# Joint one-hot counts with the first norms inside, and stack rows copied on chip, in a graph attention kernel

## The chip, the cores and the metric

One core of one Trainium2 chip. The metric is the device time of one execution in microseconds (us); a difference is told against the median of three runs of the kernel before. TensorE (PE) multiplies matrices, VectorE (DVE) and ScalarE (ACT) work elementwise, GpSimd (POOL) works elementwise and issues the indirect DMAs, SyncE (SP) issues the others.

## What is computed

N = 1250 nodes of D = 512 features, E = 21250 edges (`src`, `dst`, sorted by `dst`). Part one is four blocks of conditioned layer norm, sparse attention with four heads, a second norm and an MLP:

```python
y = _cond_layer_norm(x, cond, s1_w[i], s1_b[i], b1_w[i], b1_b[i])   # xn * (1 + scale) + bias
scores = jnp.einsum('ehd,ehd->eh', q[src], k[dst])                  # per edge
attn = softmax of scores over the edges of each src
x = x + segment_sum(attn[:, :, None] * v[dst], src) @ wo + bo
x = x + relu(norm2(x) @ m_w1[i] + m_b1[i]) @ m_w2[i] + m_b2[i]
```

`cond` is a small MLP of one number per node: `silu(emb @ f_w1 + f_b1) @ f_w2 + f_b2` with 64 sines and cosines. Part two is a relational graph layer: each edge's source row, times a weight row `w_comp[type] * edge_weight`, summed at `dst` and multiplied with eight bases. A layer norm stands behind each part.

## The kernel before

Attention is done densely, as 1250 x 1250 scores in ten row tiles of 125. An edge that occurs c times must count c times, so a bias `Lb` = ln(c)/SCALE, or -1e30 where there is no edge, is added to the scores. Everything ahead of the four blocks prepares this, and each engine runs its own instruction stream, in the order in which the code is written, with semaphores between them:

- **Edges and table.** The edge lists come in, are transposed into columns of 128 edges ("chunks", 168 with padding) in `ed`, and VectorE works out from each chunk's smallest and largest `dst` which chunks belong to which window of 125 `dst` nodes (lines 1142 to 1180). SyncE carries the chunk minima through DRAM (`chunk_dram`, lines 375 to 380) and the finished table into `tabc` (`tab_in`), from which the engines load loop bounds into registers.
- **cond.** VectorE builds the phases (lines 1119 to 1135), ScalarE takes the sine, TensorE multiplies with `fw1` (`cond_h1`), ScalarE takes the exponential (`cond_e`), VectorE finishes the silu with a reciprocal (`cond_h`, lines 1183 to 1185), TensorE multiplies with `fw2` (`cond_c`), VectorE adds a bias into `ct` (`ct_ready`, line 1187). GpSimd splits `ct` into three bf16 parts `csp` (lines 537 to 541), which SyncE copies into `condS`. The norm's weights `wf` are split likewise into `wsp` by GpSimd (line 532) and go through `stack_dram` to `stack`.
- **Counts.** For each of ten windows and each chunk VectorE writes a one-hot matrix of the sources (`OS`, 1250 wide, line 1198) and one of the destinations (`OD`, 125 wide, line 1199), in four buffers; TensorE multiplies them in ten products of 125 columns. A window has 20 chunks, in five units of four. `bias` (lines 1203 to 1211) makes `Lb` of the counts.
- **First norms.** Ten tiles of `x` are normed, scaled, transposed and split into a high and a low part; then the query and key products (`kq_proj`) and head 0 begin.
- **GpSimd's stream** is, in this order: constants, `wsp`, then it waits for `ct_ready`, `csp`, then a loop of 21 groups that gathers `w_comp` rows by edge type with eight indirect DMAs each and multiplies them into `coef` (lines 545 to 555; needed in part two only), and then, per head, the split of the next head's weights into `w_hi` and `w_lo` (`split_head`, `w_split`). TensorE waits for `w_split` ahead of each head's `kq_proj`, which stands at the end of the head before.

```python
            pool.wait_ge(s["ct_ready"], 1)
...
            with pool.Fori(0, CH // CG) as m:
...
                    pool.indirect_dma_start(cfg[:, j, :], None, A["L1_gnn_w_comp"],
```

## Time and profile before

| | |
|---|---|
| median of three runs | 2568.01 us (2566.67 to 2572.06) |
| the profiled execution | 2567.84 us, span 2566.0 us |
| TensorE / VectorE / ScalarE / GpSimd busy | 2330.8 / 1187.7 / 737.1 / 504.3 us |
| one-hot counts begin | 70.6 us |
| last count matmul, then the last `Lb` | about 267 and 273.6 us |
| first query/key product, first scores of head 0 | 321.6 and 337.9 us |
| head 1's query/key products begin | 399.8 us |

The span is what the profiler sees of the program; 1.8 us of the execution's time lie around it. Times in the rows are counted from the span's start. The stages up to 338 us are the preparation, the sixteen heads and four MLPs follow, and part two ends the program.

### The profile page before, as it was taken

Reading aid. Unit: us, or ns where it says so; the run is one execution under the profiler, and the core shown is the slowest. Engines: PE = TensorE matmul, PEld = TensorE weight load, DVE = VectorE, ACT = ScalarE, POOL = GpSimd, SP = SyncE. Lnnn points to the kernel's source line nnn. Section 1 sums busy time; section 2 is a strip of 40 time slices with the busy share of each in tenths; the row PEclk is TensorE's granted clock in tenths of the full one; section 3 lists DMA queues with packets and bytes.
Section 4 is the critical chain, followed back from the end, with each engine's and each line's share of the span. In section 5 each row is a group of like instructions: output and inputs, shape, how many; then the busy total and the mean of one; then the engine's idle time right before and its main releaser. Section 6 shows DMA issues by size and latency. Waiting matters only on the chain. (4 is left out here: it accounts for less than half of the span.)

```text
span 2566.0 us, 38051 instructions
## 1 busy us (share of the span) xinstructions
PE 2330.8 (91%) x12852; PEld 1797.2 (70%) x12853; DVE 1187.7 (46%) x2524; ACT 737.1 (29%) x1025; POOL 504.3 (20%) x554
## 2 busy tenths in 40 slices
PE   1777499999999999999999999899999969999998
PEld 0667387887658888766888875688886546666664
DVE  7878832333553333455433346433334534445452
ACT  0121143444124444411544431244442120010000
POOL 5555662000000000000000000100000035444440
PEclk9998699999999999999999999999999989999999
DMA  1211010003000000300000030100015144444441
GB/s 24 87 28 33 2 16 13 8 4 112 13 29 14 13 12 0 112 17 26 14 12 12 19 93 21 30 5 12 12 50 169 43 131 137 120 117 130 116 127 41
DMA packets 84558, 126.73 MB, mean 49 GB/s; under 512 B 20233, under 2 KB 45867, under 8 KB 84249
## 3 DMA queue, kind: packets, MB, share of 16 engines
q1 hardware_dynamic: 63033, 71.78, 9.3%
q0 software_dynamic: 21376, 53.14, 7.9%
q8 instruction: 73, 1.20, 0.2%
q14 instruction: 76, 0.62, 0.1%
HBM read 109.10 MB, written 18.08 MB: 50 GB/s over the span
## 5 line engine op out<-in xcount | busy, mean ns | idle before, releaser
L777 PE MATMUL ps<-hbuf 128*125 128x125 bf16 (+2 forms) x5200 | 715.2, 293 | 71.5 <-DVE hbuf L1199 33.2
L777 PEld LDWEIGHTS ps<-hbuf 128*125 128x125 bf16 (+2 forms) x5200 | 633.9, 177 | 183.2 <-issue 83.6
L1306 DVE CUSTOM_DVE_ANT_0 hbuf<-ps,arena 125x1250 f32<-125x1250 f32 x160 | 233.5, 1460 | 372.7 <-PE ps L777 372.7
L680 ACT ACTIVATE hbuf<-hbuf,small 125x1250 f32<-125x1250 f32 x160 | 214.2, 1339 | 346.0 <-DVE small L1311 346.0
L315 POOL CAST w_hi<-hbuf 128x1024 fp32r<-128x1024 f32 (+1 forms) x30 | 24.7, 824 | 1351.1 <-PE ps L777 697.6
L590 POOL DMA_INDIRECT hbuf<-x_dram,idx x200 | 192.9, 965 | 216.7 <-PE ps L777 177.8
L777 PE MATMUL ps<-y_hi,w_hi 128*128 128x500 f32 (+1 forms) x576 | 212.7, 369 | 11.3 <-DVE y_lo L1253 6.1
L692 ACT ACTIVATE hbuf<-ps 125x1250 f32<-125x1250 f32 x160 | 194.6, 1216 | 47.9 <-PE ps L947 47.1
L777 PE MATMUL ps<-y_hi,w_lo 128*128 128x500 f32 (+1 forms) x576 | 204.8, 356 | 0.0
L777 PE MATMUL ps<-y_lo,w_hi 128*128 128x500 f32 (+1 forms) x576 | 204.8, 355 | 0.0
L947 PEld LDWEIGHTS ps<-ident,hbuf 125*125 125x125 f32 x1600 | 196.9, 188 | 6.7
L947 PE MATMUL ps<-ident,hbuf 125*125 125x125 f32 x1600 | 200.4, 272 | 0.0
L550 POOL DMA_INDIRECT cfg<-in_L_gnn_w_comp,cfi x168 | 168.3, 1002 | 64.9 <-issue 47.6
L777 PE MATMUL ps<-arena,hbuf 128*125 128x512 f32 x384 | 180.4, 592 | 0.0
L777 PE MATMUL ps<-hbuf,w 128*128 128x250 f32 x640 | 145.1, 385 | 12.2 <-ACT hbuf L631 12.2
L777 PEld LDWEIGHTS ps<-hbuf,w 128*128 128x128 f32 x640 | 122.9, 195 | 34.8 <-ACT hbuf L631 17.3
L777 PE MATMUL ps<-w,hbuf 128*125 128x512 f32 x320 | 143.9, 592 | 0.0
L777 PE MATMUL ps<-w,arena 128*125 128x512 f32 x320 | 143.9, 592 | 0.0
L1285 DVE SCALAR_TENSOR_TENSOR qk_lo<-ps,bqk,qk_hi 128x500 fp32r<-128x500 f32 (+1 forms) x96 | 57.4, 645 | 180.1 <-ACT qk_hi L665 180.0
L1411 DVE TENSOR_TENSOR hbuf<-hbuf,ps 128x512 f32 x120 | 82.6, 689 | 124.6 <-PE ps L777 110.4
L777 PE MATMUL ps<-qk_lo,qk_hi 128*125 128x512 f32 (+1 forms) x480 | 131.2, 382 | 8.2 <-DVE qk_lo L1285 8.2
L777 PEld LDWEIGHTS ps<-y_hi,w_hi 128*128 128x128 f32 x576 | 109.9, 191 | 30.8 <-DVE y_lo L1253 7.8
(182 smaller groups left out, 2752.1 us busy)
## 6 DMA issues: line engine op xcount, KB each, us to landing
xs<-x_dram SPq DMA_DIRECT2D x4, 2500.0 KB
x_dram<-xs SPq DMA_DIRECT2D x40, 250.0 KB
w<-in_L_gnn_m_w SPq DMA_DIRECT2D x8, 1024.0 KB, 6.4
arena<-in_L_gnn_bases SPq DMA_DIRECT2D x8, 1024.0 KB, 13.6
hbuf<-in_L_gnn_wq SPq DMA_DIRECT2D x16, 256.0 KB
hbuf<-in_L_gnn_wk SPq DMA_DIRECT2D x16, 256.0 KB
hbuf<-in_L_gnn_wv SPq DMA_DIRECT2D x16, 256.0 KB
w<-in_L_gnn_wo SPq DMA_DIRECT2D x4, 1024.0 KB
```

The costliest lines, as they stand in the source:

```text
L315: eng.tensor_copy(w_hi[:, m], wqkv[:, m]).then_inc(s["w_hi"], 1)
L550: pool.indirect_dma_start(cfg[:, j, :], None, A["L1_gnn_w_comp"], bass.IndirectOffsetOnAxis(ap=cfi[:, j:j + 1], axis=0)).then_inc(s["cf_in ...
L590: pool.indirect_dma_start(G[:, r, :], None, x1_dram, bass.IndirectOffsetOnAxis(ap=idx[:, q % 2, r:r + 1], axis=0)).then_inc(s["rg_in%d" % ...
L680: act.activation(S[0:TR, t % 2], S[0:TR, t % 2], ACT.Exp, bias=nmx[:, t:t + 1], scale=SCALE, accum_out=den[:, t:t + 1]).then_inc(s["exped" ...
L692: act.activation(PT[0:TR, q % 2, :, u * TR:(u + 1) * TR], ps_t3[0:TR, :, 0:TR], ACT.Copy).then_inc(s["pt_ready"], 1)
L777: return pe.matmul(o_, l_, r_, start=start, stop=stop)
L947: last = pe.transpose(ps_t3[0:TR, k, 0:TR], S[0:TR, t % 2, k * TR:(k + 1) * TR], ident[0:TR, 0:TR])
L1285: last = dve.scalar_tensor_tensor(qk_lo[:, m, c], src, bqk[:, m:m + 1], qk_hi[:, m, c].bitcast(F32), ALU.add, ALU.subtract)
L1306: dve.tensor_tensor_reduce(out=S[0:TR, t % 2], in0=ps_s[0:TR, 0:N], in1=Lb[:, t, :], scale=1.0, scalar=-3.0e38, op0=ALU.add, op1=ALU.max, ...
L1411: dve.tensor_tensor(to, to, bank(j % 4).rearrange("p (r n) -> p r n", n=WD), ALU.add).then_inc(s["rg_acc"], 1)
```

## The change

Five things change, all ahead of head 0.

1. The one-hot matrices. An edge gets one key, 2048 * (its `dst` window) + 125 * (its `src` window) + its `dst` row, and `OS` (1250 wide) is the one-hot of this key; the second matrix `OA` (125 wide) is the one-hot of the `src` row. A chunk then takes three products of 500, 500 and 250 columns instead of ten of 125. Of a unit's four `OA`, ScalarE makes two (`Abs`, `Abs`, then one `Relu(1 - |.|)`) and VectorE two in one instruction. The counts start at -0.5 (`fill`), and `bias` is one instruction, behind three of ScalarE (`log_counts`).
2. The norms of the ten tiles go into the window loop: in window w stand `bias(w-1)`, then the low part of tile w-3, the norm of tile w-2 and the statistics of tile w-1. Tiles 8 and 9 remain behind the loop. Some query/key products move between these.
3. The window table comes ahead of the `cond` phases on VectorE. The reciprocal of `cond` stands behind window 0's one-hots and `ct` behind window 1's; ScalarE's exponential stands behind its window 0, and TensorE's product with `fw2` ahead of its window 1.
4. `wf` is loaded from ScalarE's queue and split by ScalarE (casts) and VectorE (differences), no longer by GpSimd.
5. Block 0's `stack` rows are copied on chip by six DMAs. The thirty `stack_dram` writes go out six at a time between the loads of `x` tiles.

The core of the diff, with the engine's name ahead of each part:

```diff
@@ SyncE
-            sp.wait_ge(s["memset_done"], 2)
-            for i in range(NB):
...
-                        load(wf[i * KS:i * KS + CD, c], A["L0_gnn_" + w][i], s["wf_in"])
-                    load(wf[i * KS + CD:i * KS + KS, c], A["L0_gnn_" + b][i:i + 1], s["wf_in"])
-
             sp.wait_ge(s["chunk_mm"], 1)
             for m in range(2):
...
+            sp.wait_ge(s["wsp_ready"], 1)
+            for g, b in enumerate(WEIGHT_PART):
+                sp.dma_start(stack[g * KS:(g + 1) * KS, 4:6, :].rearrange("r k d -> r (k d)"), wsp[0:KS, b, 0:2 * D]
+                             ).then_inc(s["stack0_in"], 16)
+            sp.wait_ge(s["cond_h"], 1)
+            for t in range(3):
+                sp.dma_start(xt[:, t], x_r[:, t, :]).then_inc(s["xt_in%d" % t], 16)
             sp.wait_ge(s["csp_ready"], 1)
             for g, a in enumerate(COND_PART):
                 sp.dma_start(condS[g * KS:(g + 1) * KS, :], csp[:, a, :]).then_inc(s["condS_in"], 16)
...
             head_weights(0, 0, 0)
+            for t in range(NT):
+                sp.dma_start(x_dram[t * TR:(t + 1) * TR, :], A["x"][t * TR:(t + 1) * TR, :]
+                             ).then_inc(s["x_out%d" % (t % 4)], 16)
+            for t in range(3, NT):
+                sp.wait_ge(s["y_ready"], t - 2)
+                sp.dma_start(xt[:, t % 3], x_r[:, t, :]).then_inc(s["xt_in%d" % (t % 3)], 16)
+                for g, b, i in writes[6 * (t - 3):6 * (t - 2)]:
...
+                    sp.dma_start(stack_dram[g * KS:(g + 1) * KS, 6 * i:6 * i + k, :].rearrange("r k d -> r (k d)"),
+                                 wsp[ii * KS:(ii + 1) * KS, b, 0:k * D]).then_inc(s["wstack_out"], 16)
...
@@ GpSimd
-            pool.wait_ge(s["wf_in"], 16 * NB * 10)
-            for a in range(3):
-                ch(pool.tensor_copy(wsp[:, a], wf))
-                if a < 2:
-                    ch(pool.tensor_tensor(wf, wf, wsp[:, a], ALU.subtract))
-            pool.sem_inc(s["wsp_ready"], 1)
 
             pool.wait_ge(s["ct_ready"], 1)
...
@@ ScalarE
+            for a in range(3):
+                if a:
+                    act.wait_ge(s["wsp_sub"], a)
+                act.activation(wsp[:, a], wf, ACT.Copy).then_inc(s["wsp_cast"], 1)
...
+            def src_onehots(w):
...
+                with act.Fori(0, nu) as k_:
+                    act.wait_ge(s["a_ready"], u0 + k_ + 1)
+                    for j in range(CA):
+                        c = nc.s_assert_within(first + CU * k_ + j, 0, CHP - 1)
+                        act.activation(AD[:, j, 0:TR], iota16[:, 0:TR], ACT.Abs, bias=enegr[:, ds(c, 1)]
+                                       ).then_inc(s["a_abs"], 1)
+                    act.wait_ge(s["a_abs"], CA * u0 + CA * k_ + CA)
+                    act.wait_ge(s["oh_used"], CU * u0 + CU * k_ + CA)
+                    act.activation(OA[:, 0:CA, 0:TR], AD[:, 0:CA, 0:TR], ACT.Relu, bias=one, scale=-1.0
+                                   ).then_inc(s["a_ready"], 1)
...
+                act.wait_ge(s["cnt_done"], w + 1)
+                act.wait_ge(s["dve_cnt"], w + 1)
+                act.activation(lnt[:, b], counts(w), ACT.Relu, bias=mhalf[0:TR]).then_inc(s["cnt_relu"], 1)
+                act.wait_ge(s["cnt_relu"], w + 3)
+                act.activation(lnt[:, b], lnt[:, b], ACT.Ln, bias=one[0:TR]).then_inc(s["cnt_log"], 1)
+                act.wait_ge(s["cnt_log"], w + 1)
+                act.activation(lnt[:, b], lnt[:, b], ACT.Copy, scale=1.0 / SCALE).then_inc(s["cnt_ln"], 1)
...
+            for w in range(CW):
+                src_onehots(w)
+                if w == 0:
+                    act.wait_ge(s["cond_h1"], 1)
+                    act.activation(ez, ps_t[0:CD, 0:N], ACT.Exp, bias=nb1, scale=-1.0).then_inc(s["cond_e"], 1)
+                    log_counts(0)
+                if w == 1:
+                    first_std(0)
+                if w >= 2:
+                    log_counts(w - 1)
+                if w >= 3:
+                    first_lnT(w - 3)
+                if w >= 2:
+                    first_std(w - 1)
...
@@ TensorE
+            pe.wait_ge(s["tab_in"], 16)
+            for w in range(CW):
...
+                if w == 1:
+                    pe.wait_ge(s["cond_h"], 1)
+                    for c0, cn in CHUNKS:
+                        last = mm(ps_t[0:CD, c0:c0 + cn], fw2, hh[:, c0:c0 + cn])
+                    last.then_inc(s["cond_c"], 1)
+                if w == 2:
+                    pe.wait_ge(s["ct_ready"], 1)
+                if w >= 3:
+                    first_transposed(w - 3)
+                if w != 2:
+                    pe.wait_ge(s["cnt_relu"], 3 if w == 1 else w + 1)
+                    pe.wait_ge(s["dve_cnt"], 3 if w == 1 else w + 1)
+                for b in range(3):
+                    fill(bank(b0 + b)[0:TR], True, False)
+                with pe.Fori(0, nu) as k_:
+                    for j in range(CU):
+                        pe.wait_ge(s["oh_ready"], CU * u0 + CU * k_ + j + 1)
+                        if j == 0:
+                            pe.wait_ge(s["a_ready"], u0 + k_ + 2)
+                        for b in range(3):
+                            tn = min(4, NT - 4 * b)
+                            last = mm(bank(b0 + b)[0:TR].rearrange("p (t c) -> p t c", c=P)[:, 0:tn, 0:TR],
+                                      OA[:, j, 0:TR],
+                                      OS[:, j, 4 * b * TR:(4 * b + tn) * TR].rearrange("p (t c) -> p t c", c=TR),
+                                      False, False)
+                        last.then_inc(s["oh_used"], 1)
+                for b in range(3):
+                    last = fill(bank(b0 + b)[0:TR], False, True)
+                last.then_inc(s["cnt_done"], 1)
...
@@ VectorE
+            windows_table()
+            split_further("wsp_cast", "wsp_sub", 0, wf, wf, wsp[:, 0])
+            split_further("wsp_cast", "wsp_sub", 1, wf, wf, wsp[:, 1])
             dve.wait_ge(s["cond_in"], 80)
...
             def onehots(w):
...
                 with dve.Fori(0, nu) as k_:
                     for j in range(CU):
                         c = nc.s_assert_within(first + CU * k_ + j, 0, CHP - 1)
+                        if j == CA:
+                            dve.wait_ge(s["oh_used"], CU * u0 + CU * k_ + CU)
+                            c2 = nc.s_assert_within(first + CU * k_ + CA, 0, CHP - CU + CA)
+                            dve.tensor_tensor(OA[:, CA:CU, 0:TR],
+                                              iota16[:, 0:TR].unsqueeze(1).broadcast_to([P, CU - CA, TR]),
+                                              erow_of[:, ds(c2, CU - CA)].unsqueeze(2).broadcast_to([P, CU - CA, TR]),
+                                              ALU.is_equal)
                         dve.wait_ge(s["oh_used"], CU * u0 + CU * k_ + j + 1)
-                        dve.tensor_scalar(OS[:, j, :], iota16[:, 0:N], ed[:, 0, ds(c, 1)], None, ALU.is_equal)
-                        dve.tensor_scalar(OD[:, j, 0:TR], iota16[:, ds(w * TR, TR)], ed[:, 1, ds(c, 1)], None,
+                        dve.tensor_scalar(OS[:, j, :], iota16[:, 0:N], ekey[:, ds(c, 1)], -WSTEP * w, ALU.subtract,
                                           ALU.is_equal).then_inc(s["oh_ready"], 1)
 
-            def bias(w, b):
-
-                Lw = Lb[:, :, ds(w * TR, TR)]
-                dve.wait_ge(s["cnt_relu"], w + 3)
-                dve.tensor_scalar(Lw, counts(b), 0.5, NEG, ALU.is_lt, ALU.mult).then_inc(s["cnt_neg"], 1)
+            def bias(w):
+
                 dve.wait_ge(s["cnt_ln"], w + 1)
-                dve.wait_ge(s["cnt_neg"], w + 3)
...
+            for w in range(CW):
+                onehots(w)
+                if w == 0:
+                    dve.wait_ge(s["cond_e"], 1)
+                    ch(dve.tensor_scalar(ez, ez, 1.0, None, ALU.add))
+                    ch(dve.reciprocal(ez, ez))
+                    dve.scalar_tensor_tensor(hh, ps_t[0:CD, 0:N], fb1, ez, ALU.add, ALU.mult).then_inc(s["cond_h"], 1)
+                    bias(0)
+                if w == 1:
+                    dve.wait_ge(s["cond_c"], 1)
+                    dve.tensor_scalar(ct[0:CD], ps_t[0:CD, 0:N], fb2, None, ALU.add).then_inc(s["ct_ready"], 1)
+                    first_stats(0)
+                if w >= 2:
+                    bias(w - 1)
+                    if w >= 3:
+                        first_low(w - 3)
+                    first_norm(w - 2)
+                    first_stats(w - 1)
+            bias(CW - 1)
+            dve.wait_ge(s["wstack_out"], 16 * len(WEIGHT_PART) * (NB + 1))
             split_weights(dve, 0, slice(0, 2), "wqk_in", 64)
             split_weights(dve, 0, slice(2, 3), "wv_in", 32)
-            dve.wait_ge(s["x_in"], 16)
-            for n in range(NT):
```

VectorE's stream before, from the silu of `cond` (L1183 to L1185) and `ct` (L1187) to the first one-hots; a TENSOR_LOAD reads one loop bound of the table:

```order
L1183 TENSOR_SCALAR arena<-arena 16x1250 [waits dve_pro,cond_e]
L1184 RECIPROCAL arena<-arena 16x1250 [waits dve_pro]
L1185 SCALAR_TENSOR_TENSOR arena<-ps,w,arena 16x1250 [waits dve_pro]
L1187 TENSOR_SCALAR arena<-ps,w 16x1250 [waits cond_c]
L1191 TENSOR_LOAD tabc [waits tab_in]
L1191 ISA x2
L1192 TENSOR_LOAD tabc
L1192 ISA x2
```

And now, at the end of window 0's unit of one-hots (L1302) and what follows:

```order
L1302 TENSOR_SCALAR hbuf<-iota,hbuf 128x1250
L1291 REGISTER_ALU
L1291 COMPARE_AND_BRANCH
L1379 TENSOR_SCALAR arena<-arena 16x1250 [waits cond_e]
L1380 RECIPROCAL arena<-arena 16x1250 [waits dve_pro]
L1381 SCALAR_TENSOR_TENSOR arena<-ps,w,arena 16x1250 [waits dve_pro]
L1308 SCALAR_TENSOR_TENSOR arena<-ps,hbuf 125x10x125 [waits cnt_ln]
```

and at the end of window 1's:

```order
L1302 TENSOR_SCALAR hbuf<-iota,hbuf 128x1250
L1291 REGISTER_ALU
L1291 COMPARE_AND_BRANCH
L1385 TENSOR_SCALAR arena<-ps,w 16x1250 [waits cond_c]
L1314 BN_STATS small<-arena 125x6 [waits xt_in0]
```

What moved: the silu (now L1379 to L1381) stands behind the whole one-hot loop of window 0, and `ct` (now L1385) behind that of window 1; before, both stood ahead of every one-hot.

TensorE's stream before, from the table's small product to the wait ahead of the counts:

```order
L777 MATMUL ps<-tc_,w 10x1 [waits win_count]
L777 MATMUL ps<-tc_,w 10x1
L777 MATMUL ps<-arena,w 16x512 [waits cond_h]
L777 MATMUL ps<-arena,w 16x512
L777 MATMUL ps<-arena,w 16x226
L807 UNCONDITIONAL_BRANCH [waits ct_ready,tab_in]
L807 ISA
L810 TENSOR_LOAD tabc
```

and now, from the close of window 0's counts (three `fill`s) to the opening of window 1's:

```order
L843 MATMUL ps<-zeros,small 125x512 x3
L341 TENSOR_LOAD tabc
L341 ISA x2
L341 TENSOR_LOAD tabc
L341 ISA x2
L843 MATMUL ps<-arena,w 16x512 [waits cond_h]
L843 MATMUL ps<-arena,w 16x512
L843 MATMUL ps<-arena,w 16x226
L843 MATMUL ps<-small 125x512 [waits dve_cnt,cnt_relu]
L843 MATMUL ps<-small 125x512 x2
```

What moved: the product with `fw2` (16x512, 16x512, 16x226, `cond_h`) has a whole window of counts ahead of it.

GpSimd's stream before, where it waits for `ct_ready`:

```order
L534 TENSOR_TENSOR xs<-xs,w 68x3072 [waits pool_pro]
L532 CAST w<-xs 68x3072 [waits pool_pro]
L534 TENSOR_TENSOR xs<-xs,w 68x3072 [waits pool_pro]
L532 CAST w<-xs 68x3072 [waits pool_pro]
L539 CAST arena<-arena 17x1250 [waits pool_pro,ct_ready]
L541 TENSOR_TENSOR arena<-arena 17x1250 [waits pool_pro]
L539 CAST arena<-arena 17x1250 [waits pool_pro]
L541 TENSOR_TENSOR arena<-arena 17x1250 [waits pool_pro]
L539 CAST arena<-arena 17x1250 [waits pool_pro]
L545 UNCONDITIONAL_BRANCH [waits pool_pro,edge_cols]
L545 ISA
L546 COPY cfi<-ed 128x8
```

and now:

```order
L536 IOTA w 32x1 [waits pool_pro]
L537 IOTA w 32x1 [waits pool_pro]
L543 CAST arena<-arena 17x1250 [waits pool_pro,ct_ready]
L545 TENSOR_TENSOR arena<-arena 17x1250 [waits pool_pro]
L543 CAST arena<-arena 17x1250 [waits pool_pro]
L545 TENSOR_TENSOR arena<-arena 17x1250 [waits pool_pro]
L543 CAST arena<-arena 17x1250 [waits pool_pro]
L549 UNCONDITIONAL_BRANCH [waits pool_pro,edge_cols]
L549 ISA
L550 COPY cfi<-ed 128x8
L551 REGISTER_ALU
L554 DMA cfg<-in_L_gnn_w_comp,cfi 128x8 [waits cf_idx]
```

What moved: the three casts and two differences of `wf` (68x3072) are gone; the wait for `ct_ready`, the `cond` parts and the gather loop follow each other as before.

## Rows read from the trace of the kernel before

**Rows 1.** Busy time by stage: start:end, length, engines (instructions), clock, DMA share, GB/s.
```profile
70.00:270.00 200.00, 156.68 (x2060) 143.31 (x2060) 163.83 (x418) 36.15 (x28) 113.82 (x124) 0.90 0.18 48
270.00:338.00 68.00, 35.97 (x133) 25.11 (x134) 43.70 (x81) 13.16 (x27) 41.46 (x48) 0.60 0.05 3
338.00:395.00 57.00, 55.06 (x326) 48.60 (x324) 23.08 (x59) 30.49 (x39) 34.24 (x42) 1.00 0.12 18
```

**Rows 2.** Waits of TensorE, 330 to 560 us: total, times, longest.
```profile
PE ps L777 <- POOL w_lo L318: 4.7, 1, 4.7
```

**Rows 3.** Timeline, end of the first head: start, duration, [idle before].
```profile
393.90 1.25 PE L947 MATMUL ps<-ident,hbuf 125*125 125x125 f32 x10
...
395.04 0.29 POOL L554 TENSOR_TENSOR coef<-cfg,ed 128x64 f32 x1 [2.37 <-DMA cfg<-in_L_gnn_w_comp,cfi]
...
397.43 2.34 POOL L318 TENSOR_TENSOR w_lo<-hbuf,w_hi 128x1024 fp32r<-128x1024 f32 x1 [0.19 <-POOL w_hi L315]
...
399.82 0.79 PE L777 MATMUL ps<-y_hi,w_hi 128*128 128x500 f32 x1 [4.67 <-POOL w_lo L318]
```

**Rows 4.** Timeline of GpSimd: the `cond` parts, then the table gather's groups.
```profile
69.35 1.22 POOL L539 CAST arena<-arena 17x1250 bf16<-17x1250 f32 x1 [23.08 <-DVE arena L1187]
...
79.96 0.19 POOL L546 CAST cfi<-ed 128x8 int32 x1 [0.37 <-POOL arena L539]
...
130.78 0.30 POOL L554 TENSOR_TENSOR coef<-cfg,ed 128x64 f32 x1 [4.51 <-DMA cfg<-in_L_gnn_w_comp,cfi]
...
229.04 0.99 POOL L546 CAST cfi<-ed 128x8 int32 x1 [0.48 <-POOL coef L554]
...
329.50 0.19 POOL L546 CAST cfi<-ed 128x8 int32 x1 [0.49 <-POOL coef L554]
...
368.87 0.19 POOL L546 CAST cfi<-ed 128x8 int32 x1 [0.48 <-POOL coef L554]
...
381.93 0.19 POOL L546 CAST cfi<-ed 128x8 int32 x1 [0.49 <-POOL coef L554]
```

**Rows 5.** Timeline of VectorE, 15 to 75 us.
```profile
17.50 0.86 DVE L1122 TENSOR_SCALAR arena<-arena,w 64x1250 f32<-64x1250 f32 x1
...
20.98 6.86 DVE L1131 SCALAR_TENSOR_TENSOR arena<-arena 64x1250 f32<-64x1250 f32 x3
27.87 6.48 DVE L1132 TENSOR_SCALAR arena<-arena,w 64x1250 f32<-64x1250 f32 x1
...
38.46 5.10 DVE L1146 TENSOR_SCALAR hbuf<-hbuf,tc_ 10x168 f32<-10x168 f32 x1
43.60 2.85 DVE L1147 SCALAR_TENSOR_TENSOR hbuf<-hbuf,tc_ 10x168 f32<-10x168 f32 x1
...
53.01 0.80 DVE L1183 TENSOR_SCALAR arena<-arena 16x1250 f32<-16x1250 f32 x1 [0.16 <-DVE tci L1179]
...
67.78 1.51 DVE L1187 TENSOR_SCALAR arena<-ps,w 16x1250 f32<-16x1250 f32 x1 [4.44 <-PE ps L777]
```

**Rows 6.** Timeline of SyncE's queue, 20 to 60 us.
```profile
22.51 0.79 SPq L375 DMA_DIRECT2D chunk_dram<-cmm  x2
29.67 0.83 SPq L379 DMA_DIRECT2D hbuf<-chunk_dram  x2
```

**Rows 7.** Timelines of TensorE and ScalarE around the `cond` products.
```profile
63.40 4.34 PE L777 MATMUL ps<-arena,w 16*16 16x512 f32 x6 [11.04 <-DVE arena L1185]
...
43.59 1.29 ACT L641 ACTIVATE arena<-ps,w 16x1250 f32<-16x1250 f32 x1 [3.16 <-PE ps L777]
```

**Rows 8.** Groups of instructions of the count stage, 70 to 270 us; timeline row.
```profile
L1198 DVE TENSOR_SCALAR hbuf<-iota,ed 128x1250 bf16<-128x1250 f16 x200 | 110.4, 552 | 35.9 <-issue 31.6 <-PE ps L777 3.5
...
L1199 DVE TENSOR_SCALAR hbuf<-iota,ed 128x125 bf16 (+1 forms) x200 | 62.5, 312 | 0.0
...
L1209 DVE SCALAR_TENSOR_TENSOR arena<-hbuf,arena 125x1250 f32 (+1 forms) x9 | 13.2, 1464 | 0.9
...
132.51 0.57 DVE L1198 TENSOR_SCALAR hbuf<-iota,ed 128x1250 bf16<-128x1250 f16 x1 [3.41 <-issue]
```

More of the change, by code:

```diff
@@ L638, in _ @@
             act.wait_ge(s["cond_emb"], 1)
             act.activation(emb, ph, ACT.Sin).then_inc(s["cond_emb"], 1)
-            act.wait_ge(s["cond_h1"], 1)
-            act.activation(ez, ps_s[0:CD, 0:N], ACT.Exp, bias=nb1, scale=-1.0).then_inc(s["cond_e"], 1)
             act.sem_inc(s["cnt_relu"], 2)
-            with act.Fori(0, CW // 2) as wp:
-                for b in range(2):
-                    w = 2 * wp + b
-                    act.wait_ge(s["cnt_done"], w + 1)
-                    act.wait_ge(s["dve_cnt"], w + 1)
-                    act.activation(lnt[:, b], counts(b), ACT.Relu, bias=mone[0:TR]).then_inc(s["cnt_relu"], 1)
-                    act.wait_ge(s["cnt_relu"], w + 3)
-                    act.activation(lnt[:, b], lnt[:, b], ACT.Ln, bias=one[0:TR]).then_inc(s["cnt_ln"], 1)
@@ L658, in _ @@
+            log_counts(CW - 1)
+            for n in range(CW - 3, NT):
+                first_lnT(n)
+                if CW - 1 <= n + 1 < NT:
+                    first_std(n + 1)
             with act.Fori(0, NB) as i:
@@ L882, in kq_proj @@
                 last.then_inc(s["proj"], 1)
+            for n in range(CW - 3, NT):
+                first_transposed(n)
+                if n + 1 < NT:
+                    first_cond(n + 1)
+                    if n == CW - 3:
+                        pe.wait_ge(s["w_split"], 1)
+                        pe.wait_ge(s["dve_cnt"], CW + 2)
+                    kq_piece(0, n - CW + 3)
+            kq_piece(1, 0)
+            kq_piece(1, 1)
             pe.wait_ge(s["y_low"], NT)
-            for n in range(2):
-                kq_proj(0, n)
+            kq_piece(0, 2).then_inc(s["proj"], 2)
+            kq_piece(1, 2).then_inc(s["proj"], 1)
             with pe.Fori(0, NB) as i:
@@ L1207, in bias @@
                 dve.wait_ge(s["cnt_ln"], w + 1)
-                dve.wait_ge(s["cnt_neg"], w + 3)
-                dve.scalar_tensor_tensor(Lw, lnt[:, b], 1.0 / SCALE, Lw, ALU.mult, ALU.add
-                                         ).then_inc(s["dve_cnt"], 1)
-                dve.wait_ge(s["dve_cnt"], w + 3)
-            onehots(0)
-            with dve.Fori(0, CW // 2 - 1) as wp:
-                for b in range(2):
-                    onehots(2 * wp + b + 1)
-                    bias(2 * wp + b, b)
@@ L1219, in _ @@
[L1219 to L1233 removed]
+                dve.scalar_tensor_tensor(Lb[:, :, w * TR:(w + 1) * TR], counts(w), BIG, lnt[:, w % 2],
+                                         ALU.mult, ALU.min).then_inc(s["dve_cnt"], 1)
```

328 lines of the change are left out of this document (173 added, 155 removed).

## The prediction

> **What bounds the kernel now.** I read the busy time by stage first. The 200 us of counts and the 68 us behind them keep TensorE busy for 156.7 and 36.0 us only, the second at a mean granted clock of 0.60; head 0 (338 to 395 us) keeps it busy for 55.1 of 57 us [rows 1]. So the preparation looks as if time could be won there, and the change aims at it. The second view, TensorE's waits behind the preparation, says otherwise: one wait of 4.7 us for GpSimd's `w_lo` [rows 2]. The timeline shows the place: TensorE ends head 0's last transposes at 395.15 and starts head 1's query/key products at 399.82, right after GpSimd's difference of 397.43 + 2.34 = 399.77 [rows 3]. GpSimd came to that split only when the last group of its table gather was done, at 395.33 [rows 3]. The third view is therefore GpSimd's own: it waited 23.1 us for `ct` (line 1187), began the `cond` parts at 69.35, the gather at 79.96, and went without a pause to 395.33 [rows 4]. The end of the program thus hangs on this chain: `ct_ready`, 10.6 us of `cond` parts, 21 groups, 4.4 us of split, head 1. Head 0 and all preparation lie beside it, with 4.7 us to spare. From head 1 on, program and order are the same in both kernels.
>
> **Step 1: where `ct_ready` goes.** Before: 67.78 + 1.51 = 69.3 us [rows 5]. Now:
>
> - Window table. The chunk minima are known at about 12 us; SyncE came to them at 22.51, behind the `wf` loads, which now stand on another queue. The way out to DRAM took 29.67 - 22.51 = 7.2 us [rows 6]; for the way back I take 6 (between 0 and the 8.8 us to 38.46 [rows 5, 6]). So VectorE begins near 26. The table took 38.46 to 53.01, 14.6 us, with 5.10 and 2.85 us for two instructions on 168 elements [rows 5], while GpSimd worked on `wf`. Without that neighbour I take some 7.7 us in all: 34.
> - Splits of `wf`. Two differences of 3072 columns on VectorE, scaled from 1.46 us for 1250 [rows 8], are 2 x 3.4, and a ScalarE cast between them, scaled from 1.29 for 1250 [rows 7], 3.1: 9.9 us, to 44.
> - `cond` phases. From 20.98 to 38.46 they took 17.5 us, among it 6.48 for an instruction like the one of 0.86 at 17.50 [rows 5]; three at 1.46, two at 0.86 and small ones are 6.7, and the four ahead of them 3.5: to 54. The sine (1.25, as long as the exponential) and the product with `fw1` (4.3, as that with `fw2` [rows 7]) end near 60, and TensorE starts window 0 near 61. This is some 10 us earlier than before.
> - Window 0. VectorE's 163.8 busy us less nine pairs for the bias (26) are 0.69 us a chunk for `OS` and `OD` [rows 1, 8]; with `OS` alone at 0.55 [rows 8] and half of the `OA` on ScalarE it is between 0.5 and 0.69. TensorE streams the same 1250 columns a chunk as before, 156.7/200 = 0.78 us at the clocks of that stage [rows 1]; fewer, longer products bring this to between 0.5 and 0.78, more while the clock is low. I take 12.5 us a window, nearest to the upper rows since each window begins after a pause: VectorE is done at about 73.
> - The silu. ScalarE's exponential with a table load, 2.6 us (1.29 each, [rows 7]); VectorE 53.01 to 63.40, 10.4 [rows 5, 7], TensorE 4.3 [rows 7]: 90.
> - Window 1, another 12.5 less what VectorE writes ahead, near 101, and `ct` 1.5 [rows 5]: **102.5**. That is 33 us later than before. Both ends for the unknown pieces: 93 (windows of 9, table at 31) and 108 (windows of 15).
>
> Nothing hides this: behind `ct` on GpSimd stands the whole gather, and behind the gather the split for head 1. The moves of `wf` away from GpSimd save nothing there, since it sat idle for 23.1 us ahead of `ct` anyway [rows 4].
>
> **Step 2: the pace of the gather.** Nine groups from 79.96 to 229.04 took 16.6 us each, with 4.51 us for the last landing while SyncE's DRAM writes were out; seven to 329.50 took 14.4 each; in head 0 they take 13.06 (368.87 to 381.93) [rows 4]. The writes are the same in number, so I leave nine groups slow. Of the rest, the preparation now holds five, which I put between 14.4 and 13.1, at 13.75; seven run in head 0 or while TensorE waits, the last in 13.4 as before (381.93 to 395.33 [rows 3, 4]). From 102.5 + 10.6 = 113.1: + 149.1 + 68.8 + 6 x 13.1 + 13.4 = 422.7; split 4.4: 427.1. Against 399.8 that is **+27.3 us**. Bounds for the pace: 0 (the 21 groups as before) to -12 (the slow ones at 15.5, all others at 13.06).
>
> A rule bears on the slow groups. The Trainium skill, DMA: Bandwidth & Descriptors, section SWDGE vs HWDGE vs iDMA, says that the descriptor rings which GpSimd writes lie in SBUF state from which VectorE locks it out in its two-port modes. By that rule the 1.3 us between 14.4 and 13.06 belong to VectorE's wide `tensor_scalar`s, and 200 of them in place of 400 over a longer stretch would take all five middle groups to 13.06, for a sum of +24. The rows agree in direction and do not separate this from the norms' load.
>
> **Step 3: does head 0 decide instead?** VectorE's busy work of both stages (207 us [rows 1]) falls by one bias instruction and the `OD`s to some 165, but it now stands in ten windows, each with a wait for the loop bounds (3.4 us [rows 8]) and one for ScalarE, which takes up the logarithms of the window before only after its own one-hots (two passes of 1.3, a table load of 1.3 and the new scaling, 1.2: about 4.8 us). From 56: 165 + 28 + 43 + the 15 us of the silu chain + some 20 for tiles 8 and 9, the last products and TensorE's slow starts gives head 0 at about 330, between 305 and 350, against 338 before. It ends 57 us later [rows 1], near 387, and TensorE then waits 40 us for `w_split`. Only a head 0 start after 370 would push the end out further. What the preparation gains or loses is inside this wait; the pause costs the clock no more than before, since the products at 399.82 already started slow (0.79 us for the first [rows 3]).
>
> **Sum.** The profiled execution's 2567.84 + 27.3 = 2595.1; the median is 0.2 us above it, so 2595.
>
> **Rivals.**
>
> - *Faster: the gather catches up.* Its pace is set by its neighbours (16.6, 14.4, 13.06 [rows 4]). If all 21 groups ran at 13.06, they would take 274 us and end at 387, the split at 392, and head 1's products would start when head 0 ends: with head 0 at 330 or earlier, 392 against 399.8, so 2560. It decides if the mean group is below 13.2 us (a gain of over 5 us). Against it: the writes that went with 4.51 us landings are all still there. 5%.
> - *`ct` comes much earlier than I think* (windows of 9 us, table at 31): 93 + the same chain with -6 for the pace, +18: 2586. For it: VectorE's 0.55 per `OS`. This is inside my forecast's range.
> - *Hidden after all*: `ct` at 93 and the pace at -20 would be +4, no change; 3%.
> - *Head 0 decides*: windows of over 29 us, because ScalarE's small instructions or its waits take more than 1 us a chunk; head 0 at 380 ends at 437, 2606 or more. For it: eight semaphore and three ScalarE instructions per unit that no row prices; against it: 20 chunks x 0.6 us leave it room. 7%.
>
> **How the numbers follow.** My forecast (GpSimd's chain decides, +15 to +40) has 85%; the rivals 5, 3 and 7%. Time 2595; the range for 8 in 10 is 2581 to 2608: +13 is the early `ct` with -10 of pace, +40 the late one with no help, or head 0 deciding narrowly. About 0.2% (5 us) is what a measurement can tell. Slower 0.91 (85 + 6), same 0.04, faster 0.05.
>
> **What would show it.** Right: GpSimd's wait for `ct` grows from 23 us to about 85, its first gather group starts near 113; 21 groups take 300 to 315 us; TensorE's longest wait is one of 30 to 50 us for `w_lo` ahead of head 1, and from there the rest of the program is as long as before (2566.0 - 399.8 = 2166 us). The counts start ten us earlier, with half of VectorE's wide instructions. Wrong: a wait for `w_lo` of under 10 us, a `ct` before 90, or gather groups near 13 us in the count windows; or any other stage behind 430 us that differs by more than a few us.

## The result, and the profile after

The changed kernel takes **2594.5 us** (median of 4 runs, 2592.1 to 2602.3) against 2568.5 us before: 1.05% longer, the ratio 1.0105 with a 95% interval of 1.008 to 1.013. The prediction was 2595, between 2581 and 2608. The profiled execution is the longest of the four, 2602.3 us with a span of 2600.5.

TensorE's waits behind the preparation (60 to 620 us, the line of [rows 2]), then the end of head 0, as in [rows 3]:

```profile
PE ps L843 <- POOL w_lo L330: 28.6, 1, 28.6
```

```profile
399.82 1.25 PE L1033 MATMUL ps<-ident,hbuf 125*125 125x125 f32 x10
...
424.86 0.29 POOL L558 TENSOR_TENSOR coef<-cfg,ed 128x64 f32 x1 [2.36 <-DMA cfg<-in_L_gnn_w_comp,cfi]
...
427.25 2.34 POOL L330 TENSOR_TENSOR w_lo<-hbuf,w_hi 128x1024 fp32r<-128x1024 f32 x1 [0.19 <-POOL w_hi L327]
...
429.64 0.78 PE L843 MATMUL ps<-y_hi,w_hi 128*128 128x500 f32 x1 [28.58 <-POOL w_lo L330]
```

TensorE is done with head 0 at 401.07 and gets head 1's low weights at 429.6, 29.8 us later than before. GpSimd came to them late because it began late; the rows that answer to [rows 4] and, behind them, those that answer to [rows 5, 7]:

```profile
105.20 1.22 POOL L543 CAST arena<-arena 17x1250 bf16<-17x1250 f32 x1 [90.77 <-DVE arena L1385]
...
114.94 0.48 POOL L550 CAST cfi<-ed 128x8 int32 x1 [0.37 <-POOL arena L543]
...
259.41 0.29 POOL L558 TENSOR_TENSOR coef<-cfg,ed 128x64 f32 x1 [3.83 <-DMA cfg<-in_L_gnn_w_comp,cfi]
...
329.25 0.29 POOL L558 TENSOR_TENSOR coef<-cfg,ed 128x64 f32 x1 [2.41 <-DMA cfg<-in_L_gnn_w_comp,cfi]
```

```profile
27.26 0.14 DVE L1199 CAST tc_<-tci 10x1 f32<-10x1 int32 x1 [7.13 <-DMA clo<-chunk_dram]
...
35.05 3.35 DVE L1264 TENSOR_TENSOR xs<-xs,w 68x3072 f32<-68x3072 f32 x1
41.24 3.35 DVE L1264 TENSOR_TENSOR xs<-xs,w 68x3072 f32<-68x3072 f32 x1 [2.83 <-ACT w L660]
...
61.70 13.29 PE L843 MATMUL ps<-hbuf 128*125 128x500 bf16 x60
...
84.69 4.34 PE L843 MATMUL ps<-arena,w 16*16 16x512 f32 x6 [9.05 <-DVE arena L1381]
...
103.64 1.50 DVE L1385 TENSOR_SCALAR arena<-ps,w 16x1250 f32<-16x1250 f32 x1
```

And the stages, columns as in [rows 1]: the counts, what follows to the first scores of head 0, head 0, and the wait.

```profile
70.00:270.00 200.00, 140.37 (x552) 78.22 (x551) 139.77 (x247) 97.72 (x164) 94.02 (x103) 0.78 0.16 45
270.00:344.00 74.00, 47.63 (x209) 31.40 (x207) 42.54 (x80) 35.01 (x52) 44.76 (x52) 0.79 0.07 6
344.00:401.00 57.00, 55.06 (x325) 48.84 (x325) 23.62 (x60) 28.89 (x37) 33.81 (x43) 1.00 0.11 17
401.00:430.00 29.00, 0.42 (x2) 0.36 (x2) 0.00 (x0) 1.22 (x1) 18.76 (x21) 0.57 0.06 2
```

The 200 us of the first line hold all ten windows of the kernel before, but only some eight of the changed one: its counts run from 61.70 to 305 us, and in that stretch TensorE is busy for 176.0 us (155.1 from 70.6 to 267.5 us before), VectorE for 170.1 (161.4) and ScalarE for 120.5 (35.3), at a granted clock of 0.79 (0.90). The norms, which stood behind the counts before, are inside these sums, and TensorE's is longer by its lower clock. The preparation did not get shorter: head 0's scores begin at 344.5 us, 337.9 before. The windows now follow each other at some 25 us, 20.2 before. One of them shows why:

```profile
224.94 1.28 ACT L685 ACTIVATE hbuf<-ps,small 125x1250 f32<-125x1250 f32 x1
...
226.34 1.00 DVE L1302 TENSOR_SCALAR hbuf<-iota,hbuf 128x1250 bf16<-128x1250 f16 x2
...
228.91 1.24 ACT L689 ACTIVATE hbuf<-hbuf 125x1250 f32<-125x1250 f32 x1
230.06 0.57 ACT L639 ACTIVATE y_hi<-ps 128x500 fp32r<-128x500 f32 x1
230.18 1.46 DVE L1308 SCALAR_TENSOR_TENSOR arena<-ps,hbuf 125x1250 f32<-125x1250 f32 x1 [2.85 <-ACT hbuf L689]
...
231.56 0.67 DVE L1347 TENSOR_TENSOR y_lo<-ps,y_hi 128x500 fp32r<-128x500 f32 x1
...
232.28 1.11 PE L843 MATMUL ps<-stack,condS 102*125 102x512 bf16 x2 [3.41 <-DVE y_lo L1347]
...
238.38 1.08 DVE L1302 TENSOR_SCALAR hbuf<-iota,hbuf 128x1250 bf16<-128x1250 f16 x2 [2.53 <-issue]
```

ScalarE begins the logarithm of the last counts when its own one-hots are done (224.94). VectorE, done with its one-hots at 227.3, waits 2.85 us for it, since the bias stands first; the low part of `y`, the product with `condS` (TensorE waits 3.41 us) and the norm stand behind the bias. From the last one-hot to the next window's first it is 11.0 us. TensorE's clock falls to its lower level (1.2 GHz) about when that wait ends: it is granted at 0.50 from 232 to 244.4 us, that is, through the next window's first unit.

### The profile page after: what moved, and what is told of

Its sections match the earlier page's. It is cut to its first block and busy times, and to the rows that moved or that the text cites. A ratio compares the mean times of both kernels' runs of the same rounds, so it can differ in the third digit from the quotient of the medians.

```text
span 2600.5 us, 35801 instructions
## 1 busy us (share of the span) xinstructions
PE 2338.8 (90%) x11452; PEld 1751.8 (67%) x11452; DVE 1151.3 (44%) x2373; ACT 830.3 (32%) x1198; POOL 479.5 (18%) x552
## 5 line engine op out<-in xcount | busy, mean ns | idle before, releaser
L843 PE MATMUL ps<-hbuf 125*128 125x250 f32 (+2 forms) x3800 | 715.4, 337 | 63.6 <-DMA hbuf<-x_dram,idx 22.5
L843 PEld LDWEIGHTS ps<-hbuf 125*128 125x128 f32 (+2 forms) x3800 | 581.4, 187 | 228.6 <-issue 102.2
L843 PE MATMUL ps<-y_hi,w_hi 128*128 128x500 f32 (+1 forms) x576 | 214.2, 372 | 32.6 <-POOL w_lo L330 28.6
```

The source lines that it names most:

```text
L843: return pe.matmul(o_, l_, r_, start=start, stop=stop)
```

## The experiments

In the table: the median, the ratio to the kernel before on the same chip with its interval, and from each profile the start of head 0's scores, the start of head 1's products, and the span behind that start. One profiled execution each. Where two runs are compared by their medians, one or two tenths of a per cent can lie in the chips: the kernel before took 2568.3 to 2571.9 us beside the experiments.

| run | median us | ratio (95%) | head 0 | head 1 | behind it |
|---|---|---|---|---|---|
| before | 2568.5 | | 337.9 | 399.8 | 2166.2 |
| changed | 2594.5 | 1.0105 (1.008-1.013) | 344.5 | 429.6 | 2170.9 |
| e1_gather_late | 2607.1 | 1.0140 (1.012-1.016) | 339.5 | 440.7 | 2167.9 |
| e2_before_gather_in_blocks | 2564.1 | 0.9975 (0.9965-0.9984) | 337.6 | 394.6 | 2168.2 |
| e3_after_gather_in_blocks | 2568.3 | 0.9998 (0.9986-1.0009) | 345.8 | 402.1 | 2161.8 |
| e4_cond_first | 2581.7 | 1.0044 (1.003-1.006) | 359.2 | 417.0 | 2167.6 |
| e5b_bias_behind_only | 2598.9 | 1.0110 (1.009-1.0125) | 317.5 | 426.9 | 2171.4 |
| e5_bias_behind_norms | 2538.4 | 0.9879 (0.986-0.989) | 315.5 | 371.8 | 2167.0 |
| e6_norms_behind_counts | 2627.6 | 1.0226 (1.021-1.024) | 400.3 | 458.0 | 2167.8 |
| e6b_writes_early | 2546.0 | 0.9902 (0.989-0.992) | 317.7 | 376.8 | 2169.6 |
| e7_one_onehot_on_scalar | 2574.6 | 1.0024 (1.0015-1.003) | 347.3 | 405.2 | 2165.2 |
| e8_zero_products | 2526.0 | 0.9830 (0.981-0.985) | 302.4 | 361.5 | 2169.3 |

The last column moves by 10 us at most and not with the median, so every run is told by when head 1 starts.

**Does GpSimd's late start alone make it slower?** In the kernel before, the gather loop waits for one thing more:

```diff
             pool.wait_ge(s["edge_cols"], 1)
+            pool.wait_ge(s["dve_cnt"], 4)
             with pool.Fori(0, CH // CG) as m:
```

> The kernel before, with nothing moved but one wait: GpSimd does not begin the 21 gather groups at 79.96 us but when VectorE has done the bias of window 1 (its counter at 4), which is near 110 us, about thirty us later. Theory (GpSimd's one chain decides: gather, then the split of head 1's weights): the split ends near 427 to 430 us instead of 399.8, TensorE waits for w_lo ahead of head 1 for 31 to 35 us instead of 4.7, and the kernel takes 27 to 31 us longer than before, 2595 to 2600 us. Rival (the 26 us of the change come from the preparation itself or from a slower TensorE, and the gather's start is beside it): the time stays within 5 us of before. A start that is thirty us later could also meet the quicker pace of the groups sooner (later groups lie beside less of VectorE's and ScalarE's work): then fewer than 27 us.

Window 1's bias came at 127.6 us and not near 110, so the gather started at 129.31, 49.3 us late instead of thirty. The kernel takes 37 us longer, with the old preparation in place:

```profile
PE ps L778 <- POOL w_lo L318: 44.0, 1, 44.0
```

Direction and place are as the theory has them; wait and time lie above its ranges, since the start is later than planned. The 49.3 us became 40.9 at head 1: the last groups lie in the quick stretches, and 21 of them took 306.9 us here, 315.4 before.

**And with the gather out of the chain?** Both kernels got the same move of the loop, seven groups (`GB`) in each of the blocks 0 to 2:

```diff
-            with pool.Fori(0, CH // CG) as m:
...
             with pool.Fori(0, NB) as i:
...
                 with pool.If(i < NB - 1):
+                    with pool.Fori(0, GB) as r:
+                        m = nc.s_assert_within(i * GB + r, 0, CH // CG - 1)
...
                     pool.wait_ge(s["w1_ps"], NP * (i + 1))
```

> The kernel before with the gather loop moved out of the preparation: seven of the 21 groups in each of the blocks 0 to 2, where GpSimd waits 231 us for the MLP's matmuls. Theory: head 1's weights are split long before they are wanted, the wait of 4.7 us goes, and the kernel takes 2561 to 2565 us. If the gather's DMAs and GpSimd's port also held the preparation up, head 0 begins earlier than 337.9 us and the gain is larger, up to some 20 us. Rival (the gather in the blocks collides with the weights' loads of the MLP or with VectorE): no gain, or a loss of some us spread over blocks 0 to 2.

> The changed kernel with the same move of the gather loop into blocks 0 to 2. Theory (all of the slowdown is the late end of GpSimd's chain, and the joint counts with the first norms inside are worth nothing or up to minus 7 us by themselves): TensorE's wait of 28.6 us for w_lo ahead of head 1 goes, and the time is 2563 to 2572 us, equal to the kernel before with the same move or up to 7 us above it, since head 0 began at 344.9 us and not at 337.9. Rival 1 (the changed preparation is slowed by the gather beside it): head 0 begins well before 337.9 us, near 320 to 330, and the time is 2548 to 2558 us, clearly below the other. Rival 2 (something of the change costs time behind head 1 as well): above 2575 us.

The kernel before gains 5.7 us against 2569.8 on the same chip, about its 4.7 us wait; its head 1 starts 5.2 us earlier. The changed kernel gains 26.2 us by the medians, and its head 1 starts 27.5 us earlier: TensorE goes from head 0 into head 1 without a pause.

```profile
401.08 1.25 PE L1036 MATMUL ps<-ident,hbuf 125*125 125x125 f32 x10
402.09 0.48 PE L846 MATMUL ps<-y_hi,w_hi 128*128 128x500 f32 x1
```

Head 0 starts at 345.8 without the gather beside it and at 344.5 with it (337.6 and 337.9 in the kernel before), so the gather does not hold the preparation up. What is left of the change is a preparation 8 us longer.

**`ct` back ahead of the windows.** On top of the changed kernel, the end of the `cond` chain goes ahead of window 0; VectorE's part is shown, and ScalarE's exponential and TensorE's product with `fw2` move alike:

```diff
+            dve.wait_ge(s["cond_e"], 1)
...
+            dve.wait_ge(s["cond_c"], 1)
+            dve.tensor_scalar(ct[0:CD], ps_t[0:CD, 0:N], fb2, None, ALU.add).then_inc(s["ct_ready"], 1)
             for w in range(CW):
                 onehots(w)
```

> The changed kernel with only the end of the condition chain put back ahead of window 0 on all three engines (Exp on ScalarE, silu and the bias of ct on VectorE, the product with fw2 on TensorE); joint counts and norms stay as they are. Theory (26 us of the slowdown are ct_ready at 105.1 us instead of 69.3): ct is ready near 78, the gather begins near 88, GpSimd's chain ends near 403 us, head 0 ends near 406 since window 0 begins some 10 us later and TensorE waits for the exponential's chain, and the time is 2568 to 2576 us. Rival (ct is late but the pace of the gather makes up for it, or the end of the preparation decides): less than 10 us gained over the changed kernel, above 2585 us.

12.8 us gained, and a time between the ranges of theory and rival. GpSimd did its part: `ct` at 77.6, `w_lo` split at 407.8. But head 0 ended at 417 and now decided. Its scores start 14.7 us later than in the changed kernel. Window 0's products begin 17.9 us later (79.62 against 61.70), since the whole end of the chain stands ahead of them, where the theory allowed 10; and its one-hots ran beside GpSimd's `cond` parts (77.7 to 87.4 us), so that the window's products took 21.5 us, not 13.3:

```profile
78.93 3.30 DVE L1301 TENSOR_SCALAR hbuf<-iota,hbuf 128x1250 bf16<-128x1250 f16 x2 [1.29 <-issue]
...
79.62 1.31 PE L843 MATMUL ps<-hbuf 128*125 128x500 bf16 x3 [2.06 <-DVE hbuf L1301]
...
83.50 5.16 DVE L1301 TENSOR_SCALAR hbuf<-iota,hbuf 128x1250 bf16<-128x1250 f16 x4
...
89.73 2.22 DVE L1301 TENSOR_SCALAR hbuf<-iota,hbuf 128x1250 bf16<-128x1250 f16 x4
```

Two take 3.30 us where they take 1.00 elsewhere (226.34 above), four 5.16 where they take 2.03 to 2.2. This is not a cost of the moved chain alone: in the changed kernel the same parts of GpSimd (105.2 to 114.6 us) meet window 2, where two take 2.36 us and four 2.87. The Trainium skill, SBUF — State Buffer, section SBUF: two separate sides, has the two engines share one port pair that one of them holds alone; the trace agrees, by these times.

**The order of bias and norms.** The norms stay inside the windows; only their place against the bias changes:

```diff
@@ VectorE
                 if w >= 2:
-                    bias(w - 1)
                     if w >= 3:
                         first_low(w - 3)
                     first_norm(w - 2)
                     first_stats(w - 1)
+                    bias(w - 1)
@@ ScalarE
-                if w >= 2:
-                    log_counts(w - 1)
                 if w >= 3:
                     first_lnT(w - 3)
                 if w >= 2:
+                    log_counts(w - 1)
                     first_std(w - 1)
```

> The changed kernel with the gather loop in blocks 0 to 2 (the run e3_after_gather_in_blocks), and in each window the bias of the last counts behind the norm and the statistics on VectorE; on ScalarE the copy of the transposed norm goes ahead of the logarithm. It undoes the second half of the change. Theory (between two windows' one-hots VectorE waits 2.7 us for ScalarE's logarithm chain, which begins only when ScalarE's one-hots are done, and TensorE waits 3.3 us for y_lo behind that): low part and norm run under the logarithm, a window gets 1.5 to 2.5 us shorter, eight windows 12 to 20 us, and the time is 2548 to 2557 us against 2568 of that run. Rival (the wait only moves: the norm then waits as long for the condition's product or the square root's table load, and the bias comes as late as before): within 3 us of it, 2565 to 2571 us.

> The changed kernel with that same reordering of bias and norms and nothing else: the gather stays ahead of head 1's weights on GpSimd. Theory (GpSimd's chain decides, ct_ready does not move, so whatever the windows gain is waited away ahead of head 1): the same time as the changed kernel within 3 us, 2590 to 2598 us, head 0 ends 10 to 20 us earlier and TensorE's wait for w_lo grows from 28.6 us by as much. Rival (the preparation's length counts as well): 2576 to 2585 us.

With the gather in the blocks the reordering is worth **29.9 us**, more than the 12 to 20 expected; with the gather in its old place it is worth nothing (2598.9 us, 0.9 above the theory's range): head 0 starts 27.0 us earlier, and the wait takes it all (head 1 starts 2.7 us earlier, `ct` came 0.7 us sooner and the groups ran a little faster):

```profile
PE ps L842 <- POOL w_lo L330: 51.3, 1, 51.3
```

A window of the first of the two:

```profile
211.67 0.57 ACT L642 ACTIVATE y_hi<-ps 128x500 fp32r<-128x500 f32 x1
212.14 1.29 ACT L688 ACTIVATE hbuf<-ps,small 125x1250 f32<-125x1250 f32 x1
...
213.24 1.00 DVE L1304 TENSOR_SCALAR hbuf<-iota,hbuf 128x1250 bf16<-128x1250 f16 x2
...
214.15 0.67 DVE L1349 TENSOR_TENSOR y_lo<-ps,y_hi 128x500 fp32r<-128x500 f32 x1
...
215.61 0.59 PE L845 MATMUL ps<-stack,condS 102*125 102x512 bf16 x2
...
218.58 1.43 DVE L1310 SCALAR_TENSOR_TENSOR arena<-ps,hbuf 125x1250 f32<-125x1250 f32 x1
...
221.06 1.00 DVE L1304 TENSOR_SCALAR hbuf<-iota,hbuf 128x1250 bf16<-128x1250 f16 x2 [1.06 <-issue]
```

From last one-hot to the next window's first it is 6.8 us, not 11: low part and norm run under the logarithm and the 2.85 us wait is gone, and the idle time marked "issue" is 1.06 instead of 2.5. The bounds of the next loop may be read under the 1.43 us of the bias, where in the change a 0.18 us instruction stood last; this was not tried, and in the kernel before 3.41 us of "issue" stood behind a bias of 1.46 us, whose end the code waits for [rows 8]. Eight windows by 4 us are 32; head 0 starts 30.3 us earlier.

**Joint counts without the norms inside.** From the run with the gather in the blocks, all ten norms go behind the last counts, on every engine (VectorE's part):

```diff
                 if w >= 2:
                     bias(w - 1)
-                    if w >= 3:
-                        first_low(w - 3)
-                    first_norm(w - 2)
-                    first_stats(w - 1)
             bias(CW - 1)
+            first_stats(0)
...
-            for n in range(CW - 2, NT):
-                first_low(n - 1)
+            for n in range(NT):
+                if n:
+                    first_low(n - 1)
                 first_norm(n)
```

> The run e3_after_gather_in_blocks with the ten first norms taken out of the windows and put behind the last counts, as the kernel before had them; joint one-hots, the stack's copies on chip and the condition chain stay. Theory (the joint one-hots save no time, as a unit of four chunks is paced by TensorE's 12 products of 500 columns, 2.5 us; only the norms inside save some): windows of 19 to 20.5 us, ten norms of 5 to 6 us behind them, head 0 begins 15 to 35 us later than in that run, and the time is 2580 to 2605 us. Rival (the norms inside cost in the windows, by waits, as much as they save behind them): within 5 us of 2568 us.

59 us slower than that run, outside the range, for a reason that neither theory had: SyncE's six writes of stack rows ahead of each `x` tile.

```profile
289.54 18.14 SPq L430 DMA_DIRECT2D stack_dram<-w  x6
...
306.79 0.69 DVE L1310 BATCH_NORM_STATS2 small<-arena 125x6 f32<-125x512 f32 x1 [18.71 <-DMA arena<-in_x]
```

A window hides them (in the run with the norms inside, VectorE shows no wait for an `x` tile from 128 to 320 us), a norm does not. So the same with the thirty writes issued in one go during the windows:

```diff
+            for g, b, i in writes:
...
             for t in range(3, NT):
                 sp.wait_ge(s["y_ready"], t - 2)
                 sp.dma_start(xt[:, t % 3], x_r[:, t, :]).then_inc(s["xt_in%d" % (t % 3)], 16)
-                for g, b, i in writes[6 * (t - 3):6 * (t - 2)]:
...
```

> The run e6_norms_behind_counts with one thing mended: SP issues the 30 writes of the stack rows during the windows, and no longer six of them ahead of each x tile, for which VectorE waited 18.7 us per norm there. So it is joint counts with all ten norms behind them. From that run: the last bias ends at 252 us, windows of 17 us against 20.2 of the kernel before. Theory (joint one-hots by themselves save about 3 us per window; the norms inside, with the bias ahead of them, gave back more than that): ten norms of 5.5 to 6.5 us, head 0 begins 315 to 328 us, and the time is 2543 to 2560 us, below the 2568 of the changed kernel with the same gather. Rival (the norms behind the counts cost more than inside, whatever the order of the bias): 2568 us or above.

2546.0, inside the range and 22 us below the same kernel with the norms inside and the bias ahead of them. The tenth bias ends at 251.25 us, where the kernel before ends its tenth at 273.6; a window is 16.7 us against 20.2. So the joint one-hots, with the rest of the change, were worth some 20 us (head 0 at 317.7 against 337.6), and the norms inside the windows, in the change's order, gave all of it back and 8 us more; in the other order they save 7.6 us over this run by the medians, 5.0 by head 1's start. The early writes came with this run only; that they cost or save nothing where the norms stand inside was not tried.

**Fewer one-hots on ScalarE.**

```diff
-    CW, CU, CA = NT, 4, 2
+    CW, CU, CA = NT, 4, 1
```

> The run e3_after_gather_in_blocks with one of the four destination one-hots of a unit made by ScalarE instead of two, and three by VectorE's one wide comparison. VectorE's comparison grows from 0.42 us to about 0.6, ScalarE's work per unit falls from 1.2 us plus gaps to 0.7. Theory (TensorE paces a unit, and at a window's start the first products wait for ScalarE's pair of one-hots): a unit stays at 2.5 us, the start gets 0.3 to 0.8 us shorter, the time is 2561 to 2568 us. Rival 1 (VectorE paces the unit): 0.2 us more per unit, 50 units, 2574 to 2580 us. Rival 2 (ScalarE's late logarithm is what a window waits for, and it begins sooner with less one-hot work): 8 to 15 us gained.

6.3 us slower by the medians, 3.1 at head 1, which is the time of rival 1. Its reading, that VectorE and not TensorE paces a unit, fits the run without this edit: in a window's later units VectorE's rows have no gap, 0.34 us from the comparison's start to the first one-hot and 2.17 from there to the next comparison.

```profile
222.24 0.42 DVE L1300 TENSOR_TENSOR hbuf<-iota,hbuf 128x250 bf16<-128x250 f16 x1
222.58 2.03 DVE L1305 TENSOR_SCALAR hbuf<-iota,hbuf 128x1250 bf16<-128x1250 f16 x4
```

But its price, 0.2 us a unit, is not what happened. TensorE's waits of this run, 60 to 620 us, and a unit's comparison:

```profile
PE ps L846 <- DVE hbuf L1305: 39.4, 43, 3.4
```

```profile
224.67 0.55 DVE L1300 TENSOR_TENSOR hbuf<-iota,hbuf 128x375 bf16<-128x375 f16 x1 [0.80 <-PE ps L846]
...
227.84 0.55 DVE L1300 TENSOR_TENSOR hbuf<-iota,hbuf 128x375 bf16<-128x375 f16 x1 [0.79 <-PE ps L846]
```

A unit takes 3.17 us, not 2.50. With `CA` = 1 the wide comparison, which waits until TensorE is done with all four of the last unit, stands behind one one-hot and no longer behind two: VectorE waits 0.80 us for TensorE, and TensorE 0.81 us for VectorE. Most of this is given back at the window's end, where VectorE's wait for the logarithm falls from 2.69 to 0.75 us, as rival 2 has it. The edit changes both, so the run does not price either alone.

**The slow first unit.** In the run with the bias behind, a window's first unit took 4.6 us and the granted clock over 70 to 270 us was 0.82. In that unit (200 to 205 us) the clock was granted at 0.51, its lower level, behind a gap in which TensorE had waited for the norm and the bias; from 205 us it was 1.00. Products of zeros fill TensorE's gaps; they add nothing to the counts, whose end is now signalled behind the last six. The stage without them, and the edit:

```profile
70.00:270.00 200.00, 152.11 (x625) 87.01 (x623) 151.91 (x279) 111.46 (x187) 9.07 (x5) 0.82 0.13 45
```

```diff
+            def keep_busy(w, n, stop):
+                for b in range(n):
+                    last = fill(bank(count_banks(w) + b % 3)[0:TR], False, stop and b >= n - 3)
+                return last
...
                 if w >= 3:
                     first_transposed(w - 3)
+                    keep_busy(w - 1, 6, True).then_inc(s["cnt_done"], 1)
...
                 for b in range(3):
                     fill(bank(b0 + b)[0:TR], True, False)
+                if w >= 2:
+                    for b in range(3):
+                        fill(bank(b0 + b)[0:TR], False, False)
...
                 if w >= 2:
                     first_cond(w - 2)
+                    if w < CW - 1:
+                        keep_busy(w, 4, False)
```

> The run e5_bias_behind_norms with products of zeros on TensorE in the gap between two windows: four behind the condition's product, six behind the transposes, three ahead of the first one-hots. In that run the granted clock was 0.82 in 70 to 270 us, and the first unit of a window took 4.6 us where the others take 2.5. Theory (the first unit is slow since TensorE has idled before it): the first unit takes 2.6 to 3.3 us, a window gets 1 to 2 us shorter, and the time is 2522 to 2533 us. Rival (the first unit is slow for its one-hots, or the added products push the bias or the first products back by as much): 2536 to 2545 us.

2526.0 us, 12.4 less again, and 1.7% below the kernel before: the fastest version here. The stage of the counts and one gap:

```profile
70.00:270.00 200.00, 166.77 (x777) 96.27 (x775) 164.28 (x307) 121.98 (x203) 9.07 (x5) 0.94 0.13 45
```

```profile
195.13 12.37 PE L845 MATMUL ps<-hbuf 128*125 128x500 bf16 x60 [0.56 <-ACT hbuf L680]
...
208.42 1.03 PE L845 MATMUL ps<-zeros,small 128*125 128x512 bf16 x4
...
210.64 1.47 PE L845 MATMUL ps<-zeros,small 128*125 128x512 bf16 x6
```

Sixty products take 12.37 us, 13.9 to 14.9 in the run without the zeros; the mean granted clock is 0.94 of 2.4 GHz, and 1.00 from 195 us on, where this window's first unit starts; that unit takes 2.8 us. So the first unit was slow for the clock, as the theory has it.

## Why the prediction was right, and where it was not

**Step 1 held.** Table at 27.26 (26 said), `wf` split at 44.6 (44), `cond` phases at 54.7 (54), window 0 on TensorE at 61.70 (61), silu and the `fw2` product at 89.0 (90). From there to `ct` it was 14.6 us where 11 were allowed, so `ct` was ready at 105.1 (102.5).

**Step 2 held in the sum.** 21 groups from 114.94 to 425.15 are 310.2 us (309.6 said). Nine groups took 16.1 each while the stack writes go out (16.6 said), then five 14.0 (13.75 said; to 329.25). That the slow groups go with the writes fits the run with the late gather, where they end at 228.6 us after six groups, as they end at 229.0 after nine in the kernel before; the writes alone were not moved. Of the rule on descriptor rings little can be said, and the prediction misread its own rows there: of the 400 one-hot instructions only the 200 of 1250 columns are wide, and these are 200 in the changed kernel too; what fell away are the 200 of 125 columns, for 50 comparisons of 250. The middle groups took 14.0 us here, 14.4 in the kernel before, but 14.0 too in the run with the late gather (six groups, 242.9 to 326.7 us). So the rule's effect does not show here.

That the late start is the cause, and costs its own length less what the later groups gain, is shown by the late gather in the old kernel; that nothing else holds head 1 is shown by the gather in the blocks. The 29.8 us at head 1 against 27.3 said are `ct`'s 2.6.

**The sum.** The profiled execution, the longest, is 34.5 us above the profiled one before; 29.8 of it are head 1's start. The medians differ by 26.0. The 4.7 us between 29.8 and 34.5 are in the stages behind head 1, more than the few us that the prediction allowed there; why was not tried. The profiled execution is 7.8 us above the median, so the chain accounts for the place and the size of the loss, but that the median came within 1 us of 2595 is luck.

**Step 3 failed, without a price.** It put head 0 at 330 us, between 305 and 350; it was 344.5, and the wait 28.6 instead of 40, below the 30 to 50 that it named as a sign. Its sum has 28 us for the loop bounds, where ten at its own 3.4 are 34. The step that failed counted VectorE's wait for ScalarE as one of two waits per window and took the rest of the work as dense. The window shows a chain instead: logarithm, bias, low part, `condS` product, norm, transposes, loop bounds, 11.0 us a window with VectorE idle for about half, and behind it a first unit in which VectorE waits for a TensorE at the lower clock (0.50 from 239.4 to 244.4 us), so that a window was 25 us. The prediction also had nothing on the order of bias and norms, which the runs show to be the dearest choice of the change once the gather is out of the way: 30 us.

Not tried alone: the stack rows copied on chip, and `wf` on ScalarE's queue. The first lies beside the chain. The split of `wf` does not: it holds VectorE from 35.05 to 44.59 us, ahead of the `cond` phases and so of `ct`. Before, it ran on GpSimd, which waited 23.1 us for `ct` afterwards, but it slowed VectorE meanwhile (5.10 us for an instruction on 168 elements that now takes 0.30). What the move cost or gave `ct` is open; no run took it back.

## What to carry to other kernels

Follow an engine's own order through to the next thing it owes somebody: here the reciprocal behind one window and `ct` behind another delayed 21 gathers and a weight split that stood behind them, and no speed in the preparation could show before the gather was moved into an idle stretch. When work of two chains is interleaved on one engine, put first what others wait for and last what itself waits, here the norm ahead of the bias. Then read the granted clock of the first products behind each gap: here they ran at the lower level, and filling the gap was worth 12 us.

## What the runs showed of the hardware

- One-hots of 1250 columns on VectorE took 1.3 to 1.65 us each, not 0.5, beside GpSimd's casts and differences in SBUF; beside its indirect DMAs they took 0.5 to 0.55.
- Thirteen zero products per gap took the mean granted clock of the count stage from 0.82 to 0.94 and sixty products from 13.9 to 14.9 down to 12.4 us.
- Ahead of a window's first one-hot, where the code reads the loop's bounds, VectorE stood idle with "issue" for 2.53 us behind an instruction of 0.18 us and for 1.06 to 1.46 us behind one of 1.43; that the longer instruction hides the reading is a guess.
